# Counting matmuls two quads behind their one-hots, stores moved to ScalarE's queue, and selection ahead of the next block

## What was changed

`count` on TensorE leads by five quads; its one-hots on VectorE still lead by seven, and the tables come two quads later. ScalarE's queue issues the stores of `xl`, `x3` and `out` after it has produced the rows, and SyncE's loops only load. TensorE runs `select_sums` of a batch ahead of the next batch's window matmuls. VectorE's last sweep waits for the states to be kept in SBUF rather than stored.

```diff
--- before.py
+++ after.py
@@ -71,7 +71,7 @@
 EPS = 1e-5
 LRANK, SLOT, WEIGHT, FIRST = range(4)
 HI, LO = range(2)
-HIST_LEAD = 7
+HIST_LEAD, COUNT_LEAD = 7, 5
 ACCW = NPAD + QE
 NO_RANK = 255.0
 assert NT * P >= EDGES and NB % BT == 0 and NT % CH == 0 and QB % RING == 0 and ZROW < PROWS
@@ -270,7 +270,7 @@
         half_done, half_split = sem("half_done"), sem("half_split")
         rel_cleared = sem("rel_cleared")
         rows_stored, rank_scattered = sem("rows_stored"), sem("rank_scattered")
-        state_ready, state_stored = sem("state_ready"), sem("state_stored")
+        state_kept, state_stored = sem("state_kept"), sem("state_stored")
         scale_ready, centred, applied, split_ready = (sem(n) for n in ("scale_ready", "centred", "applied", "split_ready"))
         mix_copied, square_ready, mix_read, exp_wanted, exp_ready = (
             sem(n) for n in ("mix_copied", "square_ready", "mix_read", "exp_wanted", "exp_ready"))
@@ -307,8 +307,8 @@
 
         (STEP_STATES, STEP_FLIP, STEP_COLUMNS, STEP_PROJECT, STEP_SPLIT, STEP_PROJECT2, STEP_SPLIT2, STEP_DOTS,
          STEP_ROOT, STEP_SCORE, STEP_EXP, STEP_ELU, STEP_EXP2, STEP_MIX) = range(1, 29, 2)
-        STEP_WEIGHTS, STEP_TABLES = 2, 21
-        assert NIT // 2 == NBAT and STEP_TABLES + HIST_LEAD >= 2 * QB
+        STEP_WEIGHTS, STEP_TABLES = 2, 23
+        assert NIT // 2 == NBAT and STEP_TABLES + COUNT_LEAD >= 2 * QB and STEP_TABLES + 4 < 2 * QB
 
         def is_batch(b, batch):
 
@@ -395,19 +395,19 @@
             def load_blocks(at):
 
                 b, layer = at % NBAT, (0, 2, 3)[at // NBAT]
+                first = loaded_values(mybir.EngineType.SP, block_rank, b * BT, BT, NPAD)
                 if b == 0:
                     sp.wait_ge(partial_copied, FILLS + (layer + 1) * NQ)
                 if at >= 2:
                     sp.wait_ge(sel_ready, at - 1)
                     sp.wait_ge(flips_done, at - 1)
-                first = loaded_values(mybir.EngineType.SP, block_rank, b * BT, BT, NPAD)
                 for r in range(BT):
                     sp.dma_start(wins[:, at % 2, r, :], acc[:, bass.ds(first[r], P)]).then_inc(block_in[at % 2], 16)
                 sp.dma_start(nlr[:, at % 2, :],
                              bcast(nlr_d[b * BT:(b + 1) * BT, :].rearrange("j n -> (j n)"), P)).then_inc(block_in[at % 2], 16)
 
-            load_blocks(0)
-            load_blocks(1)
+            for b in range(NBAT):
+                load_blocks(b)
 
             def store_node_rows(to, layer):
 
@@ -428,12 +428,6 @@
                         sp.dma_start(win[:, s * TQ + t, :], by_rank[bass.ds(first[t], P), :]).then_inc(loaded[l][s], 16)
                 return stage
 
-            for b in range(NBAT):
-                if b + 2 < NBAT:
-                    load_blocks(b + 2)
-                sp.wait_ge(node_out, b + 2)
-                sp.dma_start(xl_d[b * BT * P:(b + 1) * BT * P, :].rearrange("(j k) f -> k j f", k=P),
-                             out7[:, :, 0:D]).then_inc(rows_stored, 16)
             sp.wait_ge(z_done, NBAT + 1)
             sp.dma_start(lrow_i, bcast(last_row, TP)).then_inc(lrow_in, 16)
             sp.wait_ge(rank_scattered, 16 * NB)
@@ -441,14 +435,8 @@
             store_node_rows(a_d, 1)
             sp.wait_ge(rank_scattered, 32 * NB)
             sweep(sp, [(load_windows(2, b_d), 0)])
-            for b in range(2):
+            for b in range(NBAT):
                 load_blocks(NBAT + b)
-            for b in range(NBAT):
-                if b + 2 < NBAT:
-                    load_blocks(NBAT + b + 2)
-                sp.wait_ge(state_ready, b + 1)
-                sp.dma_start(x3_d[b * BT * P:(b + 1) * BT * P, :].rearrange("(j k) f -> k j f", k=P),
-                             x7[:]).then_inc(state_stored, 16)
 
             def load_degrees(b):
 
@@ -456,17 +444,11 @@
                     sp.wait_ge(sel_ready, 2 * NBAT + b)
                 sp.dma_start(rdr, bcast(rdeg_d[b * BT:(b + 1) * BT, :].rearrange("j n -> (j n)"), P)).then_inc(rdr_in, 16)
 
-            load_blocks(2 * NBAT)
-            load_blocks(2 * NBAT + 1)
             load_degrees(0)
             for b in range(NBAT):
+                load_blocks(2 * NBAT + b)
                 if b + 1 < NBAT:
                     load_degrees(b + 1)
-                if b + 2 < NBAT:
-                    load_blocks(2 * NBAT + b + 2)
-                sp.wait_ge(out_ready, b + 1)
-                sp.dma_start(out[b * BT * P:(b + 1) * BT * P, :].rearrange("(j k) f -> k j f", k=P),
-                             x7[:]).then_inc(out_stored, 16)
             sp.wait_ge(out_stored, 16 + 16 * NBAT)
             sp.wait_ge(rows_stored, 16 + 32 * NBAT)
             sp.wait_ge(state_stored, 16 + 16 * NBAT)
@@ -743,7 +725,7 @@
                     last.then_inc(hist_pe, 1)
 
             pe.wait_ge(offs_ready, 1)
-            sweep(pe, [(sum_ranks(0, gathered_rows, None), 0), (count, HIST_LEAD)], 2, tables_on_pe)
+            sweep(pe, [(sum_ranks(0, gathered_rows, None), 0), (count, COUNT_LEAD)], 2, tables_on_pe)
 
             pe.wait_ge(hist_dve, 3)
             pe.wait_ge(partial_copied, FILLS + NQ)
@@ -760,8 +742,8 @@
                 last.then_inc(flips_done, 1)
 
             flip_windows(0)
+            select_sums(0)
             flip_windows(1)
-            select_sums(0)
             for b in range(NBAT):
                 if b + 1 < NBAT:
                     select_sums(b + 1)
@@ -869,9 +851,9 @@
 
             update_windows(NBAT)
             for b in range(NBAT):
+                select_sums(NBAT + b, b_u_parts)
                 if b + 1 < NBAT:
                     update_windows(NBAT + b + 1)
-                select_sums(NBAT + b, b_u_parts)
 
 
             def own_projections(b, q):
@@ -908,8 +890,6 @@
             neighbour_windows(2 * NBAT)
             for b in range(NBAT):
                 at = 2 * NBAT + b
-                if b + 1 < NBAT:
-                    neighbour_windows(at + 1)
                 pe.wait_ge(rows_copied, at + 1)
                 pe.wait_ge(sel_ready, at + 1)
                 pe.wait_ge(mix_copied, b + 1)
@@ -919,6 +899,8 @@
                     mm(to, ident[:], own[:, b * BT + r:b * BT + r + 1, :].broadcast_to([P, 2, D]), start=False, stop=False)
                     last = mm(to, ones_b[:], b_n_parts, start=False)
                 last.then_inc(sums_done, 1)
+                if b + 1 < NBAT:
+                    neighbour_windows(at + 1)
 
 
         @block.scalar
@@ -1022,6 +1004,12 @@
             sweep(act, [(refill(partial_done, FILLS), 0)], 2)
             act.wait_ge(hist_dve, 3)
             act.wait_ge(zeroed, 16 * 3)
+            def store_xl(b):
+
+                act.wait_ge(node_out, b + 2)
+                act.dma_start(xl_d[b * BT * P:(b + 1) * BT * P, :].rearrange("(j k) f -> k j f", k=P),
+                              out7[:, :, 0:D]).then_inc(rows_stored, 16)
+
             copy_rows(0)
             copy_rows(1)
             for b in range(NBAT):
@@ -1029,11 +1017,13 @@
                 nc.scalar.activation(std[:], var[:], ACT.Sqrt).then_inc(std_ready, 1)
                 if b >= 1:
                     rows_out(b - 1, 4, b - 1)
+                    store_xl(b - 1)
                 apply_norm(y7, h7, 1, b, norm_ready, (xt_done, b + 1))
                 columns_out(b).then_inc(xt_copied, 1)
                 if b + 2 < NBAT:
                     copy_rows(b + 2)
             rows_out(NBAT - 1, 4, NBAT - 1)
+            store_xl(NBAT - 1)
 
 
             def slopes(n, q):
@@ -1090,12 +1080,14 @@
             def new_states(b):
                 apply_norm(h7, x7, 1, NBAT + (2 * NBAT - 1 if b == NBAT - 1 else 2 * b + 2), applied,
                            (state_stored, 16 + 16 * b))
-                act.drain()
-                nc.scalar.copy(states(b), x7[:]).then_inc(state_ready, 1)
+                act.wait_ge(applied, b + 2)
+                act.dma_start(x3_d[b * BT * P:(b + 1) * BT * P, :].rearrange("(j k) f -> k j f", k=P),
+                              x7[:]).then_inc(state_stored, 16)
+                nc.scalar.copy(states(b), x7[:]).then_inc(state_kept, 1)
 
             copy_rows(NBAT)
+            copy_rows(NBAT + 1)
             root(2 * NBAT)
-            copy_rows(NBAT + 1)
             inner_norm(0)
             for b in range(1, NBAT - 1):
                 root(2 * NBAT + 2 * b - 1)
@@ -1175,6 +1167,9 @@
 
             def results(b):
                 apply_norm(y7, x7, 0, 3 * NBAT + b, out_ready, (out_stored, 16 + 16 * b))
+                act.wait_ge(out_ready, b + 1)
+                act.dma_start(out[b * BT * P:(b + 1) * BT * P, :].rearrange("(j k) f -> k j f", k=P),
+                              x7[:]).then_inc(out_stored, 16)
 
             def mix_step(b):
 
@@ -1793,7 +1788,7 @@
                     dve.sem_inc(mix_read, 1)
 
             v.memset(acc[:], 0.0)
-            dve.wait_ge(state_stored, 16 + 16 * NBAT)
+            dve.wait_ge(state_kept, NBAT)
```

## The program it belongs to

```python
x = _layernorm(x + segment_sum(edge_weight[:, None] * x[src], dst))          # layer 0
h = layernorm(x, ln_g, ln_b); xl, xr = h @ W_l + b_l, h @ W_r + b_r          # layer 1: attention
alpha = einsum(leaky_relu(xl[src] + xr[dst], 0.15), att)                     # 8 heads
x = _layernorm(x + x + relu(segment_sum(xl[src] * segment_softmax(alpha)) + bias))
m = relu(relu(concat(x[src], x[dst], edge_attr) @ W1 + b1) @ W2 + b2)        # layer 2: MLP messages
x = _layernorm(x + _layer_norm(x + relu(segment_sum(m, dst) @ Wn + bn), gamma, beta))
h_neigh = segment_sum(x[src], dst) / max(deg, 1)                             # layer 3: gated mix
fs, fn = x @ w_self + b_self, h_neigh @ w_neigh + b_neigh
low, high, identity = relu(fs + fn), relu(fs - fn), relu(x @ w_id + b_id)
x = _layernorm(x + 3 * (att_low * low + att_high * high + att_mlp * identity))
```

## Where the time went without the edit

| | us |
|---|---|
| median of 3 runs (range) | 5209.33 (5205.15 to 5214.55) |
| the profiled execution, its span | 5218.6, 5216.6 |
| busy PE / DVE / ACT / POOL | 3323.4 / 2573.0 / 840.4 / 3281.8 |

### One profiled run, no edit

How to read it: one execution, slowest core, us unless ns; L and a number is a source line. 1 busy time by engine, 2 the same in 40 slices (tenths; PEclk the granted TensorE clock), 3 DMA queues, 4 the chain that set the end, 5 groups by cost and what they waited for, 6 DMA issues and landing times.

```text
span 5216.6 us, 79651 instructions
## 1 busy us (share of the span) xinstructions
PE 3323.4 (64%) x19067; PEld 2741.7 (53%) x19068; DVE 2573.0 (49%) x6455; ACT 840.4 (16%) x2555; POOL 3281.8 (63%) x3346
## 2 busy tenths in 40 slices
PE   3444544545568888888439999999624666556542
PEld 2333333333457777777338888888523444444332
DVE  5444444445357777777445555555434323233244
ACT  0000000000323333333111111111121000010033
POOL 5555555554277777777477777777405777777611
PEclk9999999999678888888669999999855555555566
DMA  3151111111267777676236666666311211111211
GB/s 88 41 143 41 41 42 41 41 41 36 72 164 187 186 188 186 182 191 183 57 104 158 154 153 154 152 154 155 77 36 50 52 52 52 52 52 52 57 36 39
DMA packets 603733, 514.03 MB, mean 99 GB/s; under 512 B 100255, under 2 KB 535246, under 8 KB 603615
## 3 DMA queue, kind: packets, MB, share of 16 engines
q0 software_dynamic: 105728, 217.12, 16.8%
q1 hardware_dynamic: 312718, 153.85, 11.2%
q10 hardware_dynamic: 185168, 141.77, 10.2%
HBM read 411.46 MB, written 91.26 MB: 96 GB/s over the span
## 4 chain that ended last, share of the span: by engine, by line
POOL 36%; PE 22%; issue 17%; DVEq 8%; DVE 6%; DMA 5%; SPq 3%; ACT 2%; ACTq 1%; POOLq 0%
POOL g L514 34%; PE bank L608 21%; DVEq L1316 4%; DVEq L1298 2%; DMA g<-xl,srcq 2%; SPq L405 1%; PE bank L613 1%; DVEq L324 1%; DMA work<-node_local_rank 1%; POOL b_by_rank L556 1%; DVE work L1334 1%; DMA g<-a_src,srcq 1%; POOL acc L547 1%; DVE acc L1300 1%; SPq L324 1%
## 5 line engine op out<-in xcount | busy, mean ns | idle before, releaser
L1300 DVE TENSOR_TENSOR acc<-bank,acc 128x512 f32 x588 | 407.0, 692 | 1369.5 <-PE bank L608 1331.3
L514 POOL DMA_INDIRECT g<-in_x,srcq x784 | 744.0, 949 | 529.8 <-ACT srcq L960 328.1
L608 PE MATMUL bank<-quads,g 128*128 128x128 f32 x3136 | 804.9, 438 | 422.1 <-DMA g<-x,srcq 420.1
L608 PEld LDWEIGHTS bank<-quads,g 128*128 128x128 f32 x3136 | 691.4, 325 | 606.1 <-issue 606.1
L514 POOL DMA_INDIRECT g<-xl,srcq x784 | 795.5, 1015 | 239.1 <-issue 229.0
L514 POOL DMA_INDIRECT g<-x,srcq x784 | 751.4, 958 | 285.5 <-issue 236.6
L514 POOL DMA_INDIRECT g<-a_src,srcq x784 | 766.1, 977 | 239.1 <-issue 233.6
L613 PE MATMUL bank<-ident,g 128*128 128x128 f32 x1617 | 484.5, 305 | 328.2 <-DMA g<-xl,srcq 143.9
L608 PE MATMUL bank<-quads,work 128*128 128x128 f32 x3136 | 642.2, 297 | 0.0
L608 PEld LDWEIGHTS bank<-quads,work 128*128 128x128 f32 x3136 | 540.6, 215 | 0.0
L608 PE MATMUL bank<-work 128*49 128x128 bf16 x784 | 122.2, 310 | 620.6 <-DVE work L1335 620.6
(11 more groups left out here) (334 smaller groups left out, 5093.4 us busy)
## 6 DMA issues: line engine op xcount, KB each, us to landing
partial<-acc ACTq DMA_DIRECT2D x196, 288.0 KB
work<-local_rank ACTq DMA_DIRECT2D x392, 128.0 KB
work<-xr_by_rank SPq DMA_DIRECT2D x784, 64.0 KB
work<-b_by_rank SPq DMA_DIRECT2D x784, 64.0 KB
work<-in_rel_t ACTq DMA_DIRECT2D x196, 128.0 KB
g<-in_x,srcq POOLq DMA_INDIRECT x784
g<-xl,srcq POOLq DMA_INDIRECT x784
g<-a_src,srcq POOLq DMA_INDIRECT x784
```

The lines of the kernel that those rows point to most:

```text
L514: pool.indirect_dma_start(g[:, s * TQ + t, :], None, table, bass.IndirectOffsetOnAxis(srcq[:, s * TQ + t:s * TQ + t + 1].bitcast(U32), 0), ...
L608: return nc.tensor.matmul(to, lhsT, rhs, start=start, stop=stop, skip_group_check=True)
L1300: v.tensor_tensor(window, partial_bank(l, q)[:, :], window, ALU.add).then_inc(partial_copied, 1)
```

## Timing with the edit

Faster: a run takes 9.5% less time than it did.

The kernel after takes 4716.71 us (median of 8 runs, 4704.56 to 4725.16) against 5208.58 us for the kernel before in the same series: a ratio of 0.9054, 95% interval 0.9044 to 0.9064, or 492 us less. The profiled execution took 4710.81 us with a span of 4709.1 us. The forecast was 4740 us, 4690 to 4810.

What follows compares the result with a forecast made beforehand. Bounds: TensorE and VectorE taking turns in the first sweep, then GpSimd's gathers; in node phases, SyncE's loads behind stores. 5209 - 260 + 5 - 85 - 95 - 35 = 4739 us; predicted 4740, 4690 to 4810 in 8 of 10 cases.

Steps and rivals of the forecast that it cites:

- The first sweep falls to the gathers' pace: First edge sweep: with the count five quads ahead, a quad falls from 6.43 to 5.1 us, 260 us less.
- The later tables cost 5 us: End of the first sweep: node tables come two quads later and leave their store exposed, 5 us back.
- A batch waits for a store, register loads, issues and landing on SyncE in the third layer: Third layer's node phase: these lie on a 34 us batch's chain; four to five intervals give 85 us.
- The last phase goes from 39 to 18 to 20 us a batch: Last phase: six intervals at 18 to 20 us instead of 39 give 95 us, later window matmuls included.
- The first node phase gains 35 us: First node phase: a batch goes from 20.5 to about 14 us, five times, 35 us less.
- Which part of the edit does it: Node phases: SyncE can't load the next block before storing a finished one; later window matmuls are included in 95 us.
- The sum: Whole kernel: 5209 - 260 + 5 - 85 - 95 - 35 = 4739 us.
- The strongest way to slower: Denser VectorE work keeps gathers at 6.4 us a quad, stores hold up ScalarE's norms: 5225 us; chance of slower 0.02.

## Afterwards

### Why the prediction was right

Main cause. TensorE and VectorE took turns in the first sweep because the counting matmuls of a quad waited, 3.2 us each time, for one-hots that VectorE makes only after adding that quad's sums. With the count five quads ahead and nothing else changed, the kernel fell from 5204.9 to 4933.1 us, 272 of the 492 us. The other 216 us came in the node phases. With the stores moved as well but TensorE's old order kept, the kernel took 4732.7 us: 200 us of the 216 come with the new list on SyncE. That list also reads its registers earlier and loads the first degree row ahead of the blocks; no run separates these two from the stores. They are too small to be the cause: the register reads had 1.9 to 2.6 us of the 34 us of a batch, and only the first degree row of the phase changed its place, while the batches behind the start gained 87 us in the third layer and 90 us in the last phase.

- **The first sweep falls to the gathers' pace.** The prediction took 5.1 us a quad from the last sweep's 5.06 us, and 260 us in all. Measured: 5.02 us a quad, and 1266.1 to 1001.6 us from the first gather to the last, 264.5 us. The same sweep took 1000 to 1013 us in the profiles of the five other kernels with the count moved, so the agreement with 260 us to a few us is in part luck. I had added a little for busier VectorE work; it wasn't needed: a gather took 952 ns beside 947 before. That it is the taking of turns that mattered, and not the amount of slack, the run with the count six ahead shows: 4709.2 us, the same.
- **The later tables cost 5 us.** Too much, and a larger gain at the same place was left out. The tables' store did come onto the chain, with 0.29 us of issue and 1.40 us to land; from the last sum to the first block load it is 4.2 us now and was 2.1 us before. But before, TensorE was behind the gathers: the last sums were added at 1299.5 us, 22 us after the last gather began; now they come at 1018.6 us, 6 us after it. The stretch behind the first sweep fell by 12 us with the count alone (182.4 to 170.1 us), where a loss of 5 us was forecast.
- **A batch waits for a store, register loads, issues and landing on SyncE in the third layer.** Right; the prediction gave 85 us for it. From the first batch's `y`, VectorE's first result of a batch, to the last one's it was 158.8 us before and is 71.6 us now, 87 us less, with a batch at 12.3 to 13.7 us, inside the 12 to 15 us taken for VectorE. The phase fell by 97.3 us: its first `y` also came 9 us sooner behind the last gather (27.4 us instead of 36.4), which the prediction did not price. TensorE's order is behind 6 us of this: with the old order the way is 33.3 us.
- **The last phase goes from 39 to 18 to 20 us a batch.** Right: 19.8 us between batches ((4682.90 - 4564.06)/6), which gives 90 us of the 95. The phase gained 99 us, since the first batch's mix on VectorE came 39.7 us behind the last gather instead of 48.9. This takes two edits together: with TensorE's new order and SyncE's old list it stayed at 49.0 us, since GpSimd waited for the degree row behind two blocks, and with SyncE's new list and the old order it was 51.7 us.
- **The first node phase gains 35 us.** Too much: 24 us by the stretch (170.1 us with the count alone, 146.0 us now). The last four intervals are 15.4 us on average, not 14, and only these four had been 20 to 21 us, not five; that is 20 us. The first batch began 5 us sooner behind the last gather.
- **Which part of the edit does it.** The prediction put the gain on the store ahead of the load, and only that the windows come later on TensorE's order. With the stores moved and TensorE's old order the kernel takes 4732.7 us, so that the order is worth 16 to 18 us on top. With TensorE's new order and the stores left on SyncE it takes 4863.0 us, 70 us below the count alone: the two overlap, but the order alone leaves 146 us behind. What it leaves is the load behind a store: the block's in the third layer, 22.7 us from store to store, and in the last phase the reciprocal degrees', 35.1 us from store to store. Loading the degrees from ScalarE's queue took off another 30 us.
- **The sum.** By stretches the terms gained 264.5, 12, 97, 99 and 24 us, 497 in all, where the prediction had 260, -5, 85, 95 and 35, 470 in all. That the total came so near is in part luck: the 17 us missed behind the first sweep and the 11 us too many in the first node phase partly cancel. Between the medians of the runs the gain is 492 us.
- **The strongest way to slower** was that denser VectorE work stretches the gathers and that stores hold up ScalarE. The first didn't occur (952 ns a gather). Neither did the second: an `xl` store takes 0.37 us to issue and 3.0 us to land, with 15 us between batches.

The Trainium skill, on its page "DMA: Bandwidth & Descriptors", section "Anatomy of one DMA — SWDGE (gpsimd) path", notes beside GpSimd's path that DMA engines don't wait on semaphores and that such a wait happens on the issuing sequencer. The trace of the kernel before agrees for SyncE: its store of `x3` was issued within 0.1 us of the end of ScalarE's copy of the states, and the register loads for the next block's loads, behind it in program order, began only then. The same page of the Trainium skill, section "Issuing engines are not separate DMA queues", says that issuing from several engines saves only the sequencer's issue time. Here it saved the wait in front of the issue as well: the stores' issues of 0.37 to 0.4 us were moved, with the two smaller edits of SyncE's list, and with TensorE's old order kept the kernel went from 4933.1 to 4732.7 us.

Left open: 10 us of the difference between the two profiled spans lie in the second and third layers' stretches, and no run tells what they are. The second layer's gathers alone took 1022 to 1033 us in kernels that do the same there, so this can be scatter.

### What to carry to other kernels

Where two engines exchange work in both directions once per step, look at whether either waits for something the other makes only after this same step; here one quad of distance was enough to go from 6.43 to 5.02 us a quad, the gathers' pace. Don't put a store that waits for a result in the same issuing list as prefetches: every prefetch behind it becomes part of the result's chain. Before pricing such a cycle, list everything that stands behind the store, the small loads too, and where each consumer's own program order asks for them.

### What was not expected of the hardware

The granted clock that the profile shows for the first sweep differs between kernels that do nearly the same in it, and the times there do not. From 200 to 1000 us the kernel after has 1.00, that is 2.4 GHz (busy us and count of PE, PEld, DVE, ACT, POOL, then the clock):

```profile
200.00:1000.00 800.00, 502.52 (x2065) 357.73 (x2065) 460.01 (x814) 30.74 (x159) 605.90 (x638) 1.00 0.26 69
```

With the count six quads ahead it has 0.50, 1.2 GHz:

```profile
200.00:1000.00 800.00, 503.16 (x2065) 358.12 (x2065) 460.77 (x816) 30.74 (x159) 605.60 (x639) 0.50 0.26 70
```

Yet a matmul of `quads` and `g` has a median of 421 ns in both, and the kernels take 4716.7 and 4709.2 us. In the third layer's sweep of the kernel after, at a granted clock of 0.98, float32 matmuls of the same 128x128 form have means of 275 to 288 ns against 440 ns in the first sweep; in the last sweep, at 0.52, the one of `quads` and `g` has a mean of 433 ns. Executions of the kernel before gave the whole span 0.817 at 5197.9 us and 0.81 at 5209.3, but 0.692 at 5206.2 and 0.688 at 5213.1. So the 1.00 is doubtful in the first sweep, whose matmuls are as slow as those recorded at 0.52, and no step above rests on it. The Trainium skill, "TensorE: Matmul & The Clock Gate", Part 1 (the clock gate), section "Seeing it yourself", warns that clock events in traces have been seen to be unreliable; these two rows agree.
